# Four chained layers on one core: weights split one stage ahead of use, neighbouring stages interleaved

**Profile.** One profiled execution on the slowest core, in us unless ns is written; L12 is line 12 of the kernel. 1 busy time (PEld: TensorE's weight loads), 2 busy tenths in 40 slices (PEclk: granted clock), 3 DMA queues, 4 the chain that ended last, 5 costly groups with the idle time before them and its releaser, 6 DMA issues.

```text
span 1426.6 us, 28334 instructions
## 1 busy us (share of the span) xinstructions
PE 1321.9 (93%) x11314; PEld 948.8 (67%) x11314; DVE 869.0 (61%) x2082; ACT 629.0 (44%) x1140; POOL 374.0 (26%) x341
## 2 busy tenths in 40 slices
PE   6999888889999999989999999999999996799997
PEld 4666555567777777757767666666767674477775
DVE  4578778587655555545547475747575754755553
ACT  4433333354454444565535354444444431444443
POOL 1111111135656555540000000000000000256564
PEclk9999998799999999999999999999999997999999
DMA  6110000000000000010111010111111111000000
GB/s 236 43 20 2 1 2 1 1 1 1 1 1 0 1 0 1 1 50 18 42 30 44 25 50 23 47 26 44 30 40 30 39 35 34 1 8 16 8 16 15
DMA packets 27802, 35.05 MB, mean 25 GB/s; under 512 B 4016, under 2 KB 25528, under 8 KB 26936
## 3 DMA queue, kind: packets, MB, share of 16 engines
q1 hardware_dynamic: 27672, 33.25, 8.2%
HBM read 29.05 MB, written 4.19 MB: 23 GB/s over the span
## 4 chain that ended last, share of the span: by engine, by line
PE 74%; DVE 12%; issue 6%; ACT 4%; POOL 3%; DMA 1%; DVEq 0%; POOLq 0%; SPq 0%; ACTq 0%
PE bank L676 13%; PE bank L678 11%; PE bank L677 11%; PE bank L883 5%; PE bank L861 4%; PE bank L979 4%; PE bank L725 4%; PE bank L874 3%; PE bank L809 3%; PE bank L941 3%; PE bank L902 2%; PE bank L935 2%; PE bank L895 2%; PE bank L847 2%; DVE probs L1263 1%
## 5 line engine op out<-in xcount | busy, mean ns | idle before, releaser
L1350 DVE TENSOR_TENSOR ft<-fs,bank 128x512 f32<-128x512 f32 x192 | 132.0, 687 | 186.7 <-PE bank L678 185.0
L1121 ACT ACTIVATE fs<-bank 128x512 f32<-128x512 f32 x208 | 124.5, 598 | 272.3 <-PE bank L678 272.3
L1590 POOL TENSOR_TENSOR h_lo<-y_or_h,h_hi 128x512 fp32r<-128x512 f32 x144 | 185.6, 1291 | 215.9 <-ACT h_hi L1041 215.4
L676 PE MATMUL bank<-x_hi_r,w_hi 128*128 128x512 f32 x480 | 206.5, 430 | 14.5 <-DVE arena L1363 9.7
L678 PE MATMUL bank<-x_hi_r,w_lo 128*128 128x512 f32 x480 | 192.3, 401 | 0.0
L677 PE MATMUL bank<-x_lo,w_hi 128*128 128x512 f32 x480 | 191.6, 399 | 0.0
L1144 ACT ACTIVATE fs<-bank 128x512 f32<-128x512 f32 x128 | 77.1, 603 | 168.8 <-PE bank L678 168.8
L1391 DVE TENSOR_TENSOR probs<-bank,cst 128x512 f32<-128x512 f32 x128 | 82.1, 684 | 71.0 <-PE bank L861 70.7
L1263 DVE TENSOR_TENSOR probs<-bank,cst 128x512 f32<-128x512 f32 x128 | 85.0, 686 | 63.9 <-PE bank L725 62.6
L676 PEld LDWEIGHTS bank<-x_hi_r,w_hi 128*128 128x128 f32 x480 | 92.1, 192 | 43.9 <-issue 13.2
L676 PE MATMUL bank<-h_hi,w_hi 128*128 128x512 f32 x208 | 114.0, 548 | 4.6 <-POOL h_lo L1590 4.4
(11 more groups left out here) (198 smaller groups left out, 2637.1 us busy)
## 6 DMA issues: line engine op xcount, KB each, us to landing
arena<-den_rows SPq DMA_DIRECT2D x64, 256.0 KB, 5.5
w_ffn<-in_w SPq DMA_DIRECT2D x1, 3264.0 KB, 20.2
den_rows<-rden SPq DMA_DIRECT2D x32, 64.0 KB, 1.5
out<-XT SPq DMA_DIRECT2D x8, 256.0 KB, 2.1
XT<-in_x SPq DMA_DIRECT2D x1, 1792.0 KB, 9.1
w_ffn<-in_w SPq DMA_DIRECT2D x1, 1728.0 KB, 7.1
w<-in_w SPq DMA_DIRECT2D x1, 1536.0 KB, 6.7
w<-in_sel SPq DMA_DIRECT2D x1, 1152.0 KB, 13.3
```

The lines of the kernel that those rows point to most:

```text
L676: pe.matmul(out_, w, x, start=start, stop=False)
L1121: act.activation(fs[:, s % 2, :], bank[s % 2][:, :], ACT.Silu).then_inc(f_s[i], 1)
L1350: dve.tensor_tensor(dst, fs[:, s % 2, :], bank[2 + s % 2][:, :], ALU.mult).then_inc(f_t[i], 1)
L1590: pool.tensor_tensor(h_lo[:, s % 3, :], fh[s % 3], h_hi[:, s % 3, :].bitcast(F32), ALU.subtract).then_inc(f_hl[i], 1)
```

**Timings so far.**

- time, median of 3 runs: 1434.13 us (1426.01 to 1434.76)
- profiled execution: 1428.41 us, span 1426.6 us
- TensorE (PE) busy: 1321.9 us, 93% of the span
- VectorE (DVE) busy: 869.0 us, 61%
- ScalarE (ACT) busy: 629.0 us, 44%
- GpSimd (POOL) busy: 374.0 us, 26%
- mean granted TensorE clock: 0.973

**Task.**

```python
x = ln(x + lightning_attn(x))            # stage 0: silu(x@W) for q, k, v; chunks of 128 with decay; norm; sigmoid gate; Wo
x = ln(x + moe(x, experts=32, top=8))    # stage 1: every expert's silu(x@g) * (x@u), weighted by the routing, @d, plus a shared one
x = ln(x + linear_attn(x))               # stage 2: q, k = elu(x@W)+1, v = x@W, 16 heads of 64; running state; num / den; Wo
x = ln(x + 2nd_moe(x, experts=16, top=4))# stage 3: as stage 1, and adds its own input once more
```

**Change tried.** Buffers are laid out anew: a stage's split weights lie apart from what the stage before still uses. The schedule changes with them:

- Stage 1: eight of 17 slots are split in groups 3 to 6 of stage 0, two a group; the other nine in the stage's first group, where GpSimd and no longer VectorE subtracts.
- Stage 2: the weights are loaded when stage 0 ends, and their six pieces split in groups 4 to 6 of stage 1.
- Stage 3: the nine slots are split in the last group of stage 2.
- The tail of stage 1's last group, with its last three down products, is laid into stage 2's first units; the tail of stage 2's last group into the first two groups of stage 3 at places given by hand, and the output product of that group goes to T and not to bank 6. Stage 3's first product waits for the denominators and no longer for the division.

```diff
+FIRST_SLOTS = 8
...
+EARLY0 = (("upd", 0, 0), ("upd", 3, 0))
+EARLY3 = tuple(("num", 2, m) for m in range(4)) + (("U", 2, 0), ("U", 2, 1)) + tuple(("num", 3, m) for m in range(3))
...
+TAIL1_END = (("h1", 0), ("d0", 1), ("h2", 1), ("d1", 2), ("d2", 4), ("r", 6), ("sq", 6), ("var", 9), ("ve", 9),
+             ("pow", 9), ("bc", 13), ("xo", 13))
+TAIL2_END = (
+    (("y0", 11), ("y1", 11), ("wo0", 12), ("wo1", 13), ("wo2", 14), ("wo3", 15), ("r", 17), ("sq", 17), ("var", 19),
+     ("ve", 19), ("pow", 19), ("bc", 23), ("xo", 23), ("logit", 26), ("sig", 26), (0, 27), (1, 29), (2, 31), (3, 33),
+     (4, 34), (5, 35)),
+    ((6, 1), (7, 3), (8, 4), ("cwT", 8), ("cw", 8)),
...
+def units_of(g):
+
+    return ([("first", u) for u in FIRST2] if g == 0 else []) + [(list_of(g), u) for u in LISTS2[list_of(g)]]
...
+    def ended(stage, where, own=None):
+        def hook(u):
+            for name, at in where:
+                if at == u:
+                    tail(stage, NG - 1, 1, name)
+            if own:
+                own(u)
+        return hook
+
     for g in range(NG):
         main(0, g, g % 2, hooked0(hosted0(g)))
-    for stage in range(1, 4):
-        if stage == 1:
-            main(1, 0, 0, hooked0([(name, g, at) for name, at, g in TAIL0_END]))
-        else:
-            main(stage, 0, 0, hooked(stage, stage - 1, NG - 1, 1))
-        for g in range(1, NG):
-            units = LAST2 if stage == 2 and g == NG - 1 else None
-            main(stage, g, g % 2, hooked(stage, stage, g - 1, 1 - g % 2, units))
+    for g in range(NG):
+        main(1, g, g % 2, hooked0(TAIL0_END) if g == 0 else hooked(1, 1, g - 1, 1 - g % 2))
+    for g in range(NG):
+        units = LAST2 if g == NG - 1 else None
+        main(2, g, g % 2, ended(1, TAIL1_END) if g == 0 else hooked(2, 2, g - 1, 1 - g % 2, units))
+    for g in range(NG):
+        own = hooked(3, 3, g - 1, 1 - g % 2) if g else None
+        main(3, g, g % 2, ended(2, TAIL2_END[g], own) if g < 2 else own)
...
-        w2_flat, at_w2 = slab("w2", 3 * H2 * D2)
-        w2 = w2_flat[:, :].rearrange("p (k e) -> p k e", k=3)
-        sel_stage = w2_flat[0:96, 0:(NPAIR[0] + NPAIR[1]) * P]
-        w2_lo = over("w2_lo", at_w2, [P, 3, H2 * D2])
-        w2_hi = over("w2_hi", at_ffn + (NPAIR[1] + 1) * 3 * E * 4, [P, 3, H2 * D2])
+        early, at_early = slab("early", 3 * H2 * D2)
...
+        first_hi = over("w_hi0_first", at_early, [P, FIRST_SLOTS, 3, E])
+        other_hi = over("w_hi0_other", at_arena, [P, NPAIR[0] + 1 - FIRST_SLOTS, 3, E])
+        last_hi = over("w_hi1", at_arena + 3456 * 4, [P, NPAIR[1] + 1, 3, E])
+        w_hi = [[first_hi[:, s, :, :] if s < FIRST_SLOTS else other_hi[:, s - FIRST_SLOTS, :, :]
+                 for s in range(NPAIR[0] + 1)],
+                [last_hi[:, s, :, :] for s in range(NPAIR[1] + 1)]]
+        h_hi = over("h_hi", at_probs, [P, 3, GROUP])
+        h_lo = over("h_lo", at_probs + 3 * GROUP * 4, [P, 3, GROUP])
+
+        w2 = arena[:, 3456:6528].rearrange("p (k e) -> p k e", k=3)
+        w2_lo = over("w2_lo", at_arena + 3456 * 4, [P, 3, H2 * D2])
+        w2_hi = over("w2_hi", at_arena + 6528 * 4, [P, 3, H2 * D2])
...
+        def sums_in(stage, g):
+
+            return T if stage == 2 and g == NG - 1 else bank[6]
...
+                if stage == 1 and g == 0:
+                    sp.wait_ge(a_mask, NG * NC * 4)
+                    sp.dma_start(w2, a["w2"]).then_inc(d_w2, 16)
+                if stage == 2 and g == 1:
...
-                    pe.wait_ge(t_r, NG * (1 + 2 * i) + g)
-                product(bank[6][:, :], w_hi[i][:, s, 2, :], w_lo[i][:, s, 2, :], h_hi[:, s % 3, :],
+                    pe.wait_ge(t_r, NG * (1 + 2 * i) + g - (i == 1 and g == 0))
...
-                                pe.wait_ge(c_yT, NG * 8)
+                                pe.wait_ge(c_den, NG * 8 - 1)
...
+                for u, (kind, unit) in enumerate(units_of(g)):
+                    if kind == "first" and unit == ("q", 0, 0):
+                        pe.wait_ge(c_wl, 6)
+                        pe.wait_ge(f_s[0], NG * (NPAIR[0] + 1))
+                        pe.wait_ge(xl_ready, NG + 1)
+                    elif kind == "first" and unit == ("q", 2, 0):
+                        pe.wait_ge(f_t[0], NG * (NPAIR[0] + 1))
...
+                        if g == NG - 1:
+                            pe.wait_ge(t_cw, 2 * NG - 1)
                     for p in range(2 * m, 2 * m + 2):
-                        last = pe.matmul(bank[6][:, :], w2o[:, p, :], yT2[:, p, :],
+                        last = pe.matmul(sums_in(stage, g)[:, :], w2o[:, p, :], yT2[p // 4][:, p % 4, :],
...
-                    if g == NG - 1 and unit == ("upd", 3, 0):
-                        act.wait_ge(d_w13[0], 16)
-                        act.wait_ge(centred, CENTRED[0])
-                        split_weights(0, 0)
-                        split_weights(0, 1)
+                    if unit in EARLY0 and 3 <= g < 7:
+                        if g == 3:
+                            act.wait_ge(d_w13[0], 16)
+                            act.wait_ge(centred, CENTRED[0])
+                        split_weights(0, 2 * (g - 3) + EARLY0.index(unit))
...
-                    if u == 0 and first and i == 1:
-                        act.wait_ge(d_w13[i], 16)
-                        act.wait_ge(centred, CENTRED[2 * i])
-                        act.wait_ge(c_add, NG * 8)
-                        split_weights(i, 0)
-                        split_weights(i, 1)
+                    if i == 0 and step == "gate" and g in (4, 5, 6) and s in (5, 11):
+                        act.wait_ge(d_w2, 112)
+                        k = 2 * (g - 4) + s // 8
+                        act.activation(w_piece(w2_hi, k), w_piece(w2, k), ACT.Copy).then_inc(c_wh, 1)
...
-                    if first and s + 2 < n:
-                        split_weights(i, s + 2)
+                    if i == 0 and first and FIRST_SLOTS + s < n:
+                        if s == 0:
+                            act.wait_ge(a_mask, NG * NC * 4)
+                        split_weights(0, FIRST_SLOTS + s)
...
+                    if g == NG - 1 and unit in EARLY3:
+                        if unit == EARLY3[0]:
+                            act.wait_ge(d_w13[1], 16)
+                            act.wait_ge(centred, CENTRED[2])
+                            act.wait_ge(c_filled, job_at("last", g, ("kv", NC - 1, 3)) + 1)
+                        split_weights(1, EARLY3.index(unit))
...
+                    if i == 0 and step == "gate" and g in (4, 5, 6) and s in (6, 12):
+                        k = 2 * (g - 4) + s // 8
+                        dve.wait_ge(c_wh, k + 1)
+                        dve.tensor_tensor(w_piece(w2_lo, k), w_piece(w2, k), w_piece(w2_hi, k).bitcast(F32),
+                                          ALU.subtract).then_inc(c_wl, 1)
...
+                    if stage == 1 and g == 0 and step == "up" and FIRST_SLOTS + s < NPAIR[0] + 1:
+                        k = FIRST_SLOTS + s
+                        pool.wait_ge(f_wl[0], k)
+                        pool.wait_ge(f_wh[0], k + 1)
+                        pool.tensor_tensor(w_lo[0][:, k, :, :], w_f[0][:, k, :, :], w_hi[0][k].bitcast(F32),
+                                           ALU.subtract).then_inc(f_wl[0], 1)
```

More of the change, by code:

```diff
@@ L446, in build @@
         y_or_h = sb("y_or_h", [P, 2, GROUP])
-        fh = [y_or_h[:, 0, :], y_or_h[:, 1, :], arena3[:, 3072:3584]]
+        fh = [y_or_h[:, 0, :], y_or_h[:, 1, :], probs_flat[:, 3072:3584]]
         q_extra = sb("q_extra", [P, GROUP])
         q_sel = nc.alloc_sbuf_tensor_at("q_sel", [P, 2, GROUP], F32, offset=at_sel)
-        q2 = [[arena1[:, p * GROUP:(p + 1) * GROUP] for p in range(PAIRS)],
+        q2 = [[early[:, p * GROUP:(p + 1) * GROUP] for p in range(6)]
+              + [arena4[:, p * GROUP:(p + 1) * GROUP] for p in range(2)],
               [gate[:, 0, :], gate[:, 1, :], y_or_h[:, 0, :], y_or_h[:, 1, :], q_sel[:, 0, :], q_sel[:, 1, :],
                w0[:, 0:4, :].rearrange("p k e -> p (k e)"), q_extra[:, :]]]
-        yT2 = arena2[:, :].rearrange("p (r t) -> p r t", r=PAIRS)
+        yT2 = [t.rearrange("p (r t) -> p r t", r=PAIRS // 2) for t in (arena[:, 0:2048], w_ffn[:, 3456:5504])]
         relu2 = fs
@@ L651, in main @@
                 if stage == 2:
-                    for u, (step, c, _) in enumerate(LISTS2[list_of(g)]):
+                    for u, (kind, (step, c, _)) in enumerate(units_of(g)):
                         hook(u)
@@ L766, in down @@
                 elif s == 0:
-                    pe.wait_ge(t_r, NG * (1 + 2 * i) + g)
-                product(bank[6][:, :], w_hi[i][:, s, 2, :], w_lo[i][:, s, 2, :], h_hi[:, s % 3, :],
+                    pe.wait_ge(t_r, NG * (1 + 2 * i) + g - (i == 1 and g == 0))
+                product(bank[6][:, :], w_hi[i][s][:, 2, :], w_lo[i][:, s, 2, :], h_hi[:, s % 3, :],
                         h_lo[:, s % 3, :], start=(s == 0), stop=(s == n - 1)).then_inc(f_d[i], 1)
@@ L797, in main13 @@
```

(47 more changed lines are left out.)

60 lines of the change are left out of this document (22 added, 38 removed).

**Effect.** Faster: a run takes 1.3% less time than it did.

The changed kernel takes 1413.82 us (median of 4 runs, 1408.64 to 1414.91) against 1430.91 us for the kernel before (4 runs, 1426.01 to 1434.76): 17.1 us less by the medians, and a ratio of 0.9873 with a 95% interval of 0.9846 to 0.9900.

The account below looks back on a forecast made before the run. TensorE was taken to set the time, with gains where one stage hands over to the next: 20 + 5 + 5 - 4 = 26 us off 1434, so 1408 us, range 1390 to 1428.

Parts of the forecast that it names:

- the larger chance: Whole kernel: faster by over 1%, chance 0.77, against 0.15 for within 1% and 0.08 for slower by over 1%.
- Joint of stages 2 and 3: Where stage 2 hands over to stage 3: less waiting of TensorE and less lost clock, together 20 us.
- The first part: Stage 3's start: 7 of the 9.7 us TensorE waits for stage 2's last division go; the output product may wait.
- The second: Joint of stages 2 and 3: 9 of the 15.7 us the routing-weight product waits go, as VectorE loses the splits.
- 4 us of lost clock: Joint of stages 2 and 3: 4 us come back from TensorE's clock, 0.53 of full speed after the long wait.
- Joint of stages 1 and 2: Where ScalarE is 8.66 of 10 us busy: six splits go and three last down products fill gaps, 5 us.
- Joint of stages 0 and 1: Where VectorE is 9.37 of 10 us busy: it loses its splits, half of them to GpSimd, 5 us.
- The price of the early splits: Eight splits moved into stage 0 and nine into stage 2's last group cost 4 us.
- The way to be slower: Routing still fills stage 3's first group; 17 early splits each delay masks about a microsecond: about 1451 us (slower: 0.08).

**Why the prediction was right in its direction and too large in its size.**

The kernel got faster because work and waits at the joints of its stages were laid over each other: the starts of the same work in the two traces show 32.4 us won at the joints, some 3 of them by the clock alone, and 12.6 us paid back elsewhere. The largest of these gains is that stage 3 no longer waits for stage 2's last division: its first routing-weight product comes 3.84 us after the last denominators instead of 13.78. With that wait put back alone, TensorE waited 9.7 us again and the stretch from the last denominators to the end of stage 3's second group grew by 6.5 us: the rest of the 9.9 us had only moved into stage 3's first group.

The prediction gave 1408 us, 26 us less than 1434. Measured were 1413.8 against 1430.9 us, 17.1 us less (19.8 in the two profiled runs); faster by over 1%, as the larger chance said (ratio 0.9873, 0.9846 to 0.9900). Term by term:

- *Joint of stages 2 and 3, predicted 20 us.* This is the step that failed in size: 11.6 us came (9.9 + 2.7 - 1.0). The first part was right: 7 of the 9.7 us of waiting were to go with a wait left at the output product, and with the wait put back the difference was 6.5 us, while the output product waited 3.6 us. The second, 9 of the 15.7 us that the weight product waited, was mis-sized twice. First, the 15.7 us were a sum over the whole span: the same view of the kernel before (line of the weight product, awaited, us in total, times, longest), cut to stage 1's first group and then to the joint of stages 2 and 3, has 9.2 us in five pieces there and only 6.5 us here, so that 9 could not go; after the change 2.0 us of this wait remain at the joint, and 2.6 us ahead of a split product are new.

```profile
PE bank L809 <- DVE y_or_h L1325: 9.2, 5, 2.9
...
PE bank L809 <- DVE y_or_h L1325: 6.5, 2, 4.2
```

- Second, the splits were not what filled VectorE there. The prediction read 10 us of stage 3's first group with VectorE busy for 9.52 us; the splits' own line in that stretch (busy us of VectorE, count, granted clock, DMA) shows 1.10 us, against 3.60 of 9.37 us in the stretch it read in stage 1's first group:

```profile
310.00:320.00 10.00, 3.60 (x3) 0.93 0.00 0
1230.00:1240.00 10.00, 1.10 (x2) 0.84 0.00 1
```

  With stage 3's splits put back to that stage's start and first group, and nothing else changed, its first group took 41.46 us, no longer than 41.54. With the routing of that group left out and the splits early, it took 36.02. Routing is the load, and it was not moved away. What remains over a plain group of 23.5 us is in the main the output product of 8.45 us, which TensorE has to do in any place (some 6.9 us at full clock), and a wait of 3.6 us for the division ahead of it.
- *4 us of lost clock, part of the same term.* The clock stood at half speed (1.2 GHz) for 23.9 us around that joint before (pieces of 3.4, 13.7 and 6.8 us) and for 17.0 us after (10.2, 3.4 and 3.4). Half speed loses half of such a time at most, 3.4 us of difference, and nothing while TensorE waits: 7.7 of the 13.7 us lay within the wait of 9.7 us, which was counted already. TensorE was busy for 14.4 of the 23.9 us before and 12.3 of the 17.0 us after, so that about 1 us came of the 4.
- *Joint of stages 1 and 2, predicted 5 us.* 8.4 us came. Putting the last three down products back in front took up to 4.3 of them away, 2.4 over this group and the next; the rest of the gain, with the earlier split and load of stage 2's weights, was not tried apart. But 4.2 us were given back one group later, which the prediction had not seen: the load of stage 3's weights moved by a group and met a transfer of denominators. With the load alone put one group earlier again, the second group of stage 2 fell from 74.62 to 70.47 us. About half of the 4.2 us is a half-speed stretch of the clock in that group: without one, the group took 72.2 to 72.7 us in three other runs with the load in it.
- *Joint of stages 0 and 1, predicted 5 us.* 11.4 us came (3.4 + 8.0), but the 3.4 are not the change's: where the clock stood at half speed over the whole stretch ahead of stage 1, it took 8.40 us before and 7.90 us in two runs with the changed code. The 8.0 us come from VectorE's subtractions, as predicted: with stage 1's splits put back, two at the end of stage 0 and the rest in the group and all on VectorE, its first group went from 51.16 to 59.20 us, and TensorE's waits for the weight product's inputs from 5.3 to 10.1 us. The gain was underrated; the splits stood between the products of a whole group, while the prediction looked at 10 us of it, where TensorE was idle for 3.05 us.
- *The price of the early splits, predicted 4 us.* In the two traces 7.4 us: 4.0 in stage 0 and 3.4 in the last group of stage 2. The 4.0 is one draw: in five other runs with the same stage 0 it ended 2.8 to 8.2 us later than before. It is also a net: stage 0's groups 2 to 5 grew by 10.1 us and its group 6 shrank by 6.2 us, where the centring of the weights moved from group 6 to group 2. With the splits of stage 1 put back, groups 3 to 5 fell to 31.7 us each, by 2.1, 1.9 and 1.4 us. Much of that is the clock: each of the three groups held a half-speed stretch of 3.4 us in the changed kernel and none with the splits put back. In the run with the division awaited, which has the same stage 0, group 3 took 32.4 us at full clock, 0.7 more than 31.7, against 33.8 with a half-speed stretch in it. Whether the splits bring such stretches about was not tried.
- *The way to be slower* that the prediction named held that the routing would still fill stage 3's first group and that each of 17 early splits would delay a mask by a microsecond. The first half was true: the routing still cost 6.2 us there. The second was not, in the two traces: the eight splits of stage 0 cost 4.0 us net, and putting the nine of stage 2 back gave back 2.6 us there.

So the sum 20 + 5 + 5 - 4 came out as 11.6 + 8.4 + 11.4 - 7.4 - 4.2 = 19.8 us in the two profiled runs. That it lies this near the predicted 26 us is in part luck: the joint of stages 2 and 3 gave 8.4 us less than its 20, the other two joints together 9.8 us more than their 10.

**What to carry to other kernels.**

A wait that the trace sums over the whole span must be cut to the stretch before it is spent in a sum: here 9.2 of 15.7 us stood at another joint. Moving work off a crowded stretch pays only as far as that work was what filled it, and is paid for where it goes: stage 1's splits brought 8.0 us in their group and cost stage 0 about as much in some runs, half-speed stretches included; stage 3's brought nothing. After a change of the order of transfers, look at which one now runs beside a transfer that somebody waits for: one load in another place was worth 4.2 us in its group.

**What the runs showed of the hardware.**

The same stage 0 did not take the same time. In the changed kernel and the five edits of it that leave stage 0 alone, its last value product started between 272.05 and 277.43 us. The granted clock differs with it. One stretch of stage 0 in two of these runs, that with the division awaited and that with the load of stage 3's weights earlier (length, busy us and count of PE, PEld, DVE, ACT and POOL, granted clock, DMA share, GB/s):

```profile
41.00:267.00 226.00, 197.85 (x1868) 136.75 (x1860) 172.71 (x536) 84.94 (x144) 42.75 (x63) 0.96 0.01 1
```

```profile
41.00:267.00 226.00, 197.51 (x1810) 136.41 (x1808) 167.64 (x522) 83.88 (x143) 40.62 (x61) 0.94 0.01 1
```

The clock was at 0.96 and at 0.94 in it, and stage 0 ended at 272.05 and 277.43 us. Up to stage 1's first weight product the clock stood at half speed for 27.3 and 41.0 us, and that product started at 276.79 and 284.59 us; half of the 13.7 us between, 6.8 us, is the most that half speed can have cost of the 7.8 us. The Trainium skill's page "TensorE: Matmul & The Clock Gate", Part 1, says that how many matmuls run slow at the start varies between runs of the same kernel. The start is much alike in these traces, with a half-speed stretch of 6.8 us that begins between 14.8 and 17.5 us; what differs comes later, as half-speed stretches came at other places of stage 0 in other runs, among its short waits of TensorE (the waits for the masks are 1.3 us at most). The spread of 5.4 us at its end blurs a difference of 2 to 4 us in the whole time.

VectorE's subtraction of a slot (128 x 384) did not always take the same time either. Two of those in stage 1's first group before the change (start, us, instruction):

```profile
304.90 0.55 DVE L1249 TENSOR_TENSOR w_lo<-w_ffn,w_hi 128x384 fp32r<-128x384 f32 x1
...
307.16 1.33 DVE L1249 TENSOR_TENSOR w_lo<-w_ffn,w_hi 128x384 fp32r<-128x384 f32 x1 [0.29 <-ACT w_hi L1044]
```

No GpSimd instruction ran beside the first; a subtraction on GpSimd ran beside the second for 0.92 us. Of stage 1's 17, the five with nothing beside them on GpSimd took 0.50 to 0.55 us, and each of the twelve others took 0.41 to 0.42 us more than the time for which both ran, so that the 17 took 930 ns on average. GpSimd's nine took 1008 ns after the change, hardly longer. Stage 3's nine took 0.55 us each on VectorE before, 5.0 us in all, where 15.8 us went into stage 1's 17; the gain of 8.0 us in stage 1's first group and of nothing in stage 3's fits that.
